# Exponentials by row halves in the first of two attentions, and a new order of maxima and masks in the second

### Which function is being tuned?

```python
# x: (8, 512, 128)
def attn_a(x, ...):       # 16 heads of 8; v and attn meet as written
    q, k = rotary(q), rotary(k)
    attn = softmax(einsum('abhqd,abhkd->abhqk', q, k) * hd ** -0.5)
    out = einsum('abhqk,bhkd->abhqd', attn, v)
    return out @ proj_w.T + proj_b
def attn_b(x, ...):       # 16 heads of 64, causal
    scores = einsum('bhsa,bhta->bhst', q, k) / 8
    pattern = softmax(where(causal, scores, -1e5))
    return einsum('bhsa,had->bsd', einsum('bhst,bhta->bsha', pattern, v), Wo) + bo
def ffn(x, ...):
    return x + 0.5 * (silu(layernorm(x) @ w1 + b1) @ w2 + b2)
x = x + attn_a(layernorm(x)); x = x + ffn(layernorm(x))
x = x + attn_b(layernorm(x)); x = x + ffn(layernorm(x))
```

### Which lines change?

For the first 23 units the exponential is issued as two instructions, one for each half of the slot, and the scores likewise, each half with a semaphore of its own. The first half's scores stay at the even step; the second half's are issued at the next step, ahead of that step's maxima. In the second attention three of the four steps of the first block's scores, instead of two, come ahead of the second part of the maxima, and the two halves of the mask matmuls change places.

```diff
--- before.py
+++ after.py
@@ -309,7 +309,9 @@
         max_turned = sem("a_max_turned")
         max_added = sem("a_max_added")
         s_filled = sem("a_s_filled")
+        s_first = sem("s_first")
         exp_done = sem("a_exp_done")
+        exp_first = sem("exp_first")
         pv_done = sem("a_pv_done")
         ot_copied = sem("a_ot_copied")
         o_turned = sem("a_o_turned")
@@ -824,22 +826,21 @@
                     last = nc.tensor.transpose(pX[:, qt * P:(qt + 1) * P], NMW[g % 2][:, qt, :], IDENT)
                 last.then_inc(max_turned, 1)
 
-            def score_unit(n):
+            def score_unit(n, halves=R):
                 g, kt, a = n // (HALF * TT), n // HALF % TT, n % HALF
                 pe.wait_ge(max_added, g + 1)
                 if n == 0:
                     pe.wait_ge(stacked, 4)
-                if n < FIRST_ALTERNATE:
-                    wait(pe, exp_done, n)
-                elif n == FIRST_ALTERNATE:
+                if n == FIRST_ALTERNATE:
                     pe.wait_ge(max_reduced, UNITS)
-                else:
+                elif n > FIRST_ALTERNATE:
                     pe.wait_ge(exp_done, n - 1)
-                for h in R:
+                for h in halves:
                     rows = slice(h * 2 * 32, (h + 1) * 2 * 32)
-                    last = nc.tensor.matmul(score_slot(n)[:, h, :], KP[g][a][rows, kt * P:(kt + 1) * P], QS[g][rows],
-                                            start=True, stop=True)
-                last.then_inc(s_filled, 1)
+                    if n < FIRST_ALTERNATE:
+                        wait(pe, (exp_first, exp_done)[h], n)
+                    nc.tensor.matmul(score_slot(n)[:, h, :], KP[g][a][rows, kt * P:(kt + 1) * P], QS[g][rows],
+                                     start=True, stop=True).then_inc((s_first, s_filled)[h], 1)
 
             def pv(g, kt):
                 pe.wait_ge(exp_done, (g * TT + kt + 1) * HALF)
@@ -1010,18 +1011,18 @@
                         nc.tensor.matmul(to[:, h, at:at + n], QH[r][row, qt * P:(qt + 1) * P], KH[r][row, 0:n],
                                          start=(qt != 1), stop=False, skip_group_check=True)
 
-                for half in R:
+                for half in (1, 0):
                     for h in R:
                         row = slice(h * DB, (h + 1) * DB)
                         if part == 0:
                             where = to[:, h, :].rearrange("p (a n) -> p a n", n=P)[:, 0:TT:TT - 1, half * DB:]
                             above = TRI[row, half, P:].rearrange("p (a n) -> p a n", n=P)[:, :, half * DB:]
                             last = nc.tensor.matmul(where, TRI[row, half, 0:P], above,
-                                                    start=False, stop=(half == 1), skip_group_check=True)
+                                                    start=False, stop=(half == 0), skip_group_check=True)
                         else:
                             last = nc.tensor.matmul(to[:, h, qt * P + half * DB:(qt + 1) * P], TRI[row, half, 0:P],
                                                     TRI[row, half, P + half * DB:2 * P],
-                                                    start=False, stop=(half == 1), skip_group_check=True)
+                                                    start=False, stop=(half == 0), skip_group_check=True)
                 last.then_inc(sm_filled, 1)
 
             def turn_max_b(i):
@@ -1129,13 +1130,17 @@
             turn_x(1, 0)
             keep_busy(6, pM[2])
             for k in range(-AHEAD, LAST_STEP):
+                if 0 <= k < 2 * FIRST_ALTERNATE and k % 2 == 1:
+                    score_unit(k // 2, (1,))
                 if k + AHEAD < UNITS:
                     max_unit(k + AHEAD)
                 if k < FILL_UNTIL:
                     fill_beside(k + AHEAD)
                 if k in FILL_GAP:
                     fill_gap(FILL_GAP[k], k)
-                if 0 <= k < UNITS and k % 2 == 0:
+                if 0 <= k < 2 * FIRST_ALTERNATE and k % 2 == 0:
+                    score_unit(k // 2, (0,))
+                elif 2 * FIRST_ALTERNATE <= k < UNITS and k % 2 == 0:
                     score_unit(k // 2)
                 if k == SECOND_TURNED:
                     turn_x(1, 1)
@@ -1216,10 +1221,10 @@
                 if nxt:
                     smax_unit(i + 1, 0)
                 scores_b(i, 1)
-                scores_b(i, 0, range(0, 2))
+                scores_b(i, 0, range(0, 3))
                 if nxt:
                     smax_unit(i + 1, 1)
-                scores_b(i, 0, range(2, 4))
+                scores_b(i, 0, range(3, 4))
                 scores_b(i, 2)
                 if nxt:
                     smax_unit(i + 1, 2)
@@ -1319,9 +1324,18 @@
 
             def exp_unit(n):
                 g, kt, a = n // (HALF * TT), n // HALF % TT, n % HALF
-                act.wait_ge(s_filled, n + 1)
-                wait(act, pv_done, (g - 1) * TT + kt + 1)
-                nc.scalar.activation(PR[kt][:, a:a + HALF + 1:HALF, :], score_slot(n), ACT.Exp, scale=SCALE_A).then_inc(exp_done, 1)
+                if n < FIRST_ALTERNATE:
+                    act.wait_ge(s_first, n + 1)
+                    wait(act, pv_done, (g - 1) * TT + kt + 1)
+                    nc.scalar.activation(PR[kt][:, a, :], score_slot(n)[:, 0, :], ACT.Exp, scale=SCALE_A).then_inc(exp_first, 1)
+                    act.wait_ge(s_filled, n + 1)
+                    nc.scalar.activation(PR[kt][:, a + HALF, :], score_slot(n)[:, 1, :], ACT.Exp, scale=SCALE_A)\
+                        .then_inc(exp_done, 1)
+                else:
+                    act.wait_ge(s_filled, n + 1)
+                    wait(act, pv_done, (g - 1) * TT + kt + 1)
+                    nc.scalar.activation(PR[kt][:, a:a + HALF + 1:HALF, :], score_slot(n), ACT.Exp, scale=SCALE_A)\
+                        .then_inc(exp_done, 1)
 
             def copy_out(g):
                 act.wait_ge(pv_done, (g + 1) * TT)
```

### What did one profiled run look like?

The page is one execution under the profiler, slowest core; times in us unless marked ns, Lnnn a source line. Parts: engine busy times, 40 slices in busy tenths (PEclk is TensorE's granted clock), DMA queues, the critical chain, the costliest instruction groups (busy, mean ns, idle before and its releaser), DMA issues.

```text
span 211.5 us, 4711 instructions; the slowest of 8 cores (210.7 to 211.5 us)
## 1 busy us (share of the span) xinstructions
PE 197.1 (93%) x1757; PEld 127.1 (60%) x1757; DVE 137.0 (65%) x300; ACT 128.2 (61%) x227; POOL 112.3 (53%) x156
## 2 busy tenths in 40 slices
PE   6998989999989899988999999999999999999993
PEld 6954544434443454547876756666766757558892
DVE  3979999868978564405549546566575676356651
ACT  2239959796975659673775746365747556481180
POOL 6452762997980005902520681839577685870360
PEclk9999999999999999999999999999999999999999
DMA  7999800000001000000000000335161525240001
GB/s 121 274 230 293 255 26 0 5 0 0 3 9 31 0 3 0 0 5 2 3 0 0 3 0 0 25 27 40 16 46 11 43 15 38 22 32 5 0 0 53
DMA packets 9095, 8.65 MB, mean 41 GB/s; under 512 B 1136, under 2 KB 7408, under 8 KB 8944
## 3 DMA queue, kind: packets, MB, share of 16 engines
q1 hardware_dynamic: 9072, 8.35, 22.2%
HBM read 6.31 MB, written 0.26 MB: 31 GB/s over the span
## 4 chain that ended last, share of the span: by engine, by line
PE 64%; DVE 10%; ACT 8%; DMA 5%; issue 5%; POOL 4%; SPq 1%; ACTq 0%; POOLq 0%; DVEq 0%
PE bank L1056 8%; PE bank L850 6%; PE bank L1068 5%; DMA x_all<-in_x_all 5%; PE bank L788 5%; PE bank L1010 4%; PE bank L840 4%; DVE a_neg_max L1567 4%; PE bank L927 3%; PE bank L794 2%; ACT a_probs L1324 2%; PE bank L1032 2%; POOL a_probs L642 2%; PE bank L1080 2%; PE bank L736 2%
## 5 line engine op out<-in xcount | busy, mean ns | idle before, releaser
L1567 DVE TENSOR_REDUCE a_neg_max<-bank 128x1 f32<-128x512 f32 x64 | 40.7, 682 | 7.7 <-PE bank L788 7.6
L1324 ACT ACTIVATE a_probs<-bank 128x1024 f32<-128x1024 f32 x32 | 32.5, 1026 | 12.9 <-PE bank L840 12.6
L1394 ACT ACTIVATE a_probs<-bank 128x1024 f32<-128x1024 f32 (+1 forms) x24 | 22.9, 956 | 13.4 <-PE bank L1056 13.3
L613 POOL TENSOR_TENSOR f_rstd<-f_var,minus_half 128x2 f32<-128x2 f32 x8 | 5.5, 704 | 37.2 <-DVE f_var L1611 37.2
L1685 DVE TENSOR_REDUCE a_neg_max<-bank 128x2 f32<-128x768 f32 (+1 forms) x16 | 17.5, 1091 | 10.9 <-PE bank L1022 10.9
L642 POOL TENSOR_SCALAR_AFFINE_SELECT a_probs<-a_probs 128x256 f32<-128x256 f32 (+1 forms) x24 | 11.9, 513 | 20.6 <-ACT a_probs L1394 20.6
L1068 PE MATMUL bank<-a_probs,x_all 128*64 128x512 f32 (+3 forms) x128 | 19.9, 442 | 0.5 <-POOL a_probs L642 0.5
L850 PE MATMUL bank<-a_probs,a_v_stack 128*32 128x512 f32 x128 | 17.9, 604 | 0.8 <-ACT a_probs L1324 0.8
L658 POOL TENSOR_TENSOR a_probs<-a_probs 128x512 f32<-128x512 f32 (+1 forms) x14 | 15.4, 1099 | 1.6
L1068 PEld LDWEIGHTS bank<-a_probs,x_all 128*64 128x64 f32 x128 | 8.1, 136 | 10.4 <-issue 7.7
L788 PE MATMUL bank<-b_k,b_q 64*128 64x512 f32 x32 | 13.0, 461 | 1.1 <-ACT b_k L1317 0.8
(11 more groups left out here) (231 smaller groups left out, 513.7 us busy)
## 6 DMA issues: line engine op xcount, KB each, us to landing
a_probs<-b_recip_den SPq DMA_DIRECT2D x48, 32.0 KB, 3.3
x_all<-in_x_all SPq DMA_DIRECT2D x4, 256.0 KB, 4.3
x_all<-in_x_all SPq DMA_DIRECT2D x2, 512.0 KB, 11.5
b_raw<-in_wqk_b SPq DMA_DIRECT2D x1, 1024.0 KB, 13.0
wide_consts<-in_wide SPq DMA_DIRECT2D x1, 704.0 KB, 11.7
fc_q<-in_fc_q SPq DMA_DIRECT2D x2, 256.0 KB, 12.6
b_raw<-in_wv_b SPq DMA_DIRECT2D x1, 512.0 KB, 12.2
b_wo<-in_wo SPq DMA_DIRECT2D x1, 512.0 KB, 10.7
```

What stands on the lines that cost most here:

```text
L1324: nc.scalar.activation(PR[kt][:, a:a + HALF + 1:HALF, :], score_slot(n), ACT.Exp, scale=SCALE_A).then_inc(exp_done, 1)
L1394: nc.scalar.activation(to, src, ACT.Exp, scale=SCALE_B).then_inc(b_exp, 1)
L1567: nc.vector.tensor_reduce(NMW[g % 2][:, qt, 32 * p:32 * p + 1], pM[n % 3][:], AX.X, ALU.max, negate=True)\
```

### How long did it take before?

| | before |
|---|---|
| median of 3 runs | 212.54 us (212.38 to 213.06) |
| the profiled execution, time / span | 213.29 / 211.5 us |
| PE busy | 197.1 us, 93% |
| DVE busy | 137.0 us, 65% |
| ACT busy | 128.2 us, 61% |
| POOL busy | 112.3 us, 53% |
| chain that ended last | PE 64%, DVE 10%, ACT 8%, DMA 5%, issue 5%, POOL 4% |

### Faster or slower?

The edit cost 2.4% of the run time.

The changed kernel takes 217.9 us where it was forecast at 210.4: the two undisturbed runs gave 217.87 and 217.93 us against 212.74 us before, a ratio of 1.024 (95% interval 1.022 to 1.026). Two further executions took 217.78 and 227.00 us.

A forecast was written before the change was run, and what follows sets the result against it. The prediction took the first attention's turn of scores and exponential through one score slot, 1.71 us, as the bound. It summed 212.5 - 1.1 (first attention) - 1.0 (second attention) to about 210.4 us, range 207.8 to 212.9 us.

The forecast's parts named there:

- one score slot bound the clean stretch: First attention, until its maxima are done: scores and exponential take turns through one slot, one exponential every 1.71 us.
- a loop of 1.28 us: First attention, turns where nothing else intrudes: half an exponential, 0.60 us, plus 0.68 us of waiting for scores.
- a bound of 1.36 us by DVE: First attention, plain turns: DVE's maxima, 2 x 0.68 us, set the turn, 0.35 us less than now.
- where 1.96 was forecast: First attention, every second turn: value product between the halves, 0.45 + 1.06 + 0.45 us, 0.25 us more than now.
- The second attention was forecast to give 1.0 us: Second attention: one more score pair ahead of the second maximum saves 1.0 us; the reversed masks save nothing.
- the whole wait for DVE's maxima: Second attention: PE waited 1.3 us in all for DVE ahead of the maxima, partly filled by the extra score pair.
- 1.66 us: First attention: mean turn after the change, 0.05 us less than now, applied to 23 turns.
- ACT's other copies: First attention: no longer wholly hidden in ACT's gap, but the spare score slot of either half gives about as much back.
- 1.1 us less: First attention: total saving forecast over 23 turns at 0.05 us each.
- The way to the other side: First attention: most turns stretch past 1.71 us, 0.1 us on each of 23, kernel 213.5 us; slower by over 0.3%: 0.16.
- the halves' scores no longer running side by side on PE: First attention, part of the slower case: split scores lose their parallel running on PE; 0.1 us a turn with other causes.
- Two half exponentials: First attention, ACT: two halves at 0.60 us each cost 1.20 us instead of 1.02 for a whole one.

### Why was the prediction wrong?

**Main cause.** The second half's scores were put at the next step, so on PE they stand behind all that the even step issues: the product with the values, projections, transposes. PE runs its matmuls in order, and ACT waited for the second halves. With the halves kept and both halves' scores issued at the even step, the kernel took 211.23 us instead of 217.9, where the kernel before took 212.85. With only the product with the values moved behind the second half it took 213.23 us, so 4.7 of these 6.7 us hang on that product. In both differences about 1 us is the lower clock; counted in turns of the first attention alone it is 3.8 of 5.4 us. The Trainium skill ("PSUM — Partial Sum Buffer", section "Engine vs sequencer instructions") says that matmuls start and complete in program order; the trace agrees: the second half's scores start at 69.03 us, 0.99 us after the product that was issued ahead of them.

**What was right.** That one score slot bound the clean stretch: before, PE waited 0.21 us for the slot to come free, and ACT stood idle for 0.68 us until the scores were in it. Single turns came near the forecast too. Two of the 22 took 1.25 us, where a loop of 1.28 us and a bound of 1.36 us by DVE were forecast, and three of the ten with the product with the values took 1.84 to 1.94 us, where 1.96 was forecast. The second attention was forecast to give 1.0 us; changed alone it took 211.85 us against 212.85, 1.0 us less. The size was partly luck. The forecast took 1.3 us for the whole wait for DVE's maxima there, but that was one group of weight loads. Over all of them it was 2.0 us, and 1.0 with that part changed alone.

**The step that failed.** The prediction took 1.66 us, the mean of a plain turn (1.36) and one with the product (1.96), for all 23 turns, and said that ACT's other copies would be paid back by the spare half slot, so it put them at nothing. Both failed. Over 22 turns the sum went from 42.35 to 46.88 us, 4.5 us longer, where 1.1 us less had been forecast. The ten turns with the product with the values took 2.24 us on average instead of 1.96, against 1.86 before. The other twelve were to fall to 1.36 us; they took 2.04, against 1.98 before. Most turns carry more than the two clean kinds do. In one a projection stood between the halves beside the product with the values, the halves started 2.16 us apart, and the turn took 3.23 us instead of 2.40. The copies were not paid back: with one behind the late second half a turn took 2.38 us, without it 1.92, while before the same kind of copy ran within ACT's 0.68 us of idle time. Even before, the mean turn was 42.35 / 22 = 1.93 us, not the 1.71 of the clean stretch that the prediction read. It also priced a delay of ACT alone, while the matmuls of the maxima stand in the same order behind the late half: DVE did 40 maxima in 35 to 75 us instead of 42.

**The way to the other side** was named: value product and copies stretching most turns. But it was priced at 0.1 us a turn and at 213.5 us in all (its own terms give 212.5 + 2.3 - 1.0 = 213.8). It was 0.2 us a turn (4.5 / 22). What it blamed first, the halves' scores no longer running side by side on PE, is not it: in the kernel that took 211.23 us they also run one after the other where ACT sets the pace (0.90 us for the two at 66.12 us, against 0.50 at 67.57 us before).

**A mis-sized term.** Two half exponentials were counted as 1.20 us. Back to back they take 1.08: the second starts 0.49 us after the first. Splitting the exponentials alone cost 0.8 us in all (213.68 against 212.85 us, ratio 1.006). The Trainium skill ("ScalarE: Activation LUTs", section "What ACT_TABLE_LOAD costs") states an overlap of about 93 ns for neighbouring activations; the trace shows 0.60 - 0.49 = 0.11 us. The rival reading, that this cost of ACT explains the loss, fell with it.

**A term that was missing.** About 1 us is the granted clock. In the two runs of 217.9 us a core at a mean of 0.992 spanned 216.2 us and was the slowest, where the slowest core at 1.000 spanned 215.0 and 215.4 us. The windows of core 7, kernel after, show such a dip (length, then PE, PEld, DVE, ACT, POOL busy, PEclk, DMA share, GB/s):

```profile
50.00:55.00 5.00, 3.80 (x26) 1.39 (x16) 3.15 (x8) 2.64 (x6) 4.34 (x3) 0.95 0.00 0
55.00:60.00 5.00, 4.46 (x18) 1.31 (x16) 3.52 (x7) 3.00 (x6) 5.00 (x9) 0.71 0.00 0
```

The clock falls towards the lower level, 1.2 of 2.4 GHz, after the stretch in which PE was busy least. Core 1 of the kernel before had there:

```profile
50.00:55.00 5.00, 4.57 (x31) 1.94 (x27) 4.38 (x10) 3.72 (x5) 4.92 (x3) 1.00 0.00 0
```

That the late half thins out PE's work and so brings the dip was only argued. For it speaks that the dips were gone in the kernels with the product moved (4.81 of 5 us busy in that window) and with the scores together (4.56); in neither did PE wait 1.0 us there for a copy of ACT, as it did in the changed kernel. Against a simple link speaks that core 1 of the changed kernel was busy for just as little there, 3.79 of 5 us, and kept its full clock in that run; so this figure alone does not decide which core dips. Two matmuls added at every fourth step did not test it well: the window stayed at 3.98 of 5 us, PE's wait of 1.0 us stayed in it, the dips stayed, and the kernel took 219.9 to 220.3 us. And with only the exponentials split some runs had a core at 0.984, whose clock was low from 38 to 45 us, ahead of this stretch; so another reason is not excluded, and the cause stays open. The Trainium skill ("TensorE: Matmul & The Clock Gate", section "What's actually happening") says that the gate goes by how busy PE has been recently; the two kernels without dips agree, and core 1 shows that the busy time of this one window does not settle it.

### What carries over to other kernels?

When a dependent pair is split to overlap two engines, list what the in-order engine has between the two halves in every turn, not only in the clean one, and what the other engine then has behind the late half. The idea here was sound and its place was wrong: issued together the same halves gave 0.6 us beside the second attention's 1.0 (211.23 against 211.85 us), one step later they cost about 6 (217.9 against 211.85 us). And take the mean turn over the whole stage (1.93 us), not the tidy stretch (1.71 us), as the base of a sum.

### What did the runs show of the hardware?

Two exponentials of 128x512 back to back last 1.08 us, one of 128x1024 lasts 1.02; splitting one costs 0.06 us and not the 0.17 that their lengths suggest. Matmuls added where PE seemed to wait were not free: those at every fourth step, 11 pairs of 256 columns, each behind a wait for a maximum of DVE, brought the fastest core from 214.2 to 215.9 us. A lower granted clock can strike one core of eight and set the kernel's time: 216.2 us beside neighbours of 214.3 to 215.7.
